# First expert product in 64-row halves instead of 128-row tiles, in a two-layer mixture-of-experts kernel

### Which function is being tuned?

```python
    for e in range(NUM_EXPERTS):                     # 8 experts, D_FF = 512, N_EMBD = 128
        expert_mask = jnp.any(top_idx == e, axis=-1)
        h = jax.nn.relu(flat_x @ W1[e] + b1[e])      # first product
        y = h @ W2[e] + b2[e]                        # second product
        w = router_weights[:, e] * expert_mask.astype(x.dtype)
        final_output = final_output + y * w[:, None]
...
    x = x + 0.5 * _L0_ffn_ref(_layernorm(x, axis=-1), ...)
    x = x + _L0_attn_ref(_layernorm(x, axis=-1), ...)
    x = x + 0.5 * _L0_ffn_ref(_layernorm(x, axis=-1), ...)
```

### Which lines change?

Each product of the first kind is given as two products with 64 moving columns each, that write to the two halves of the same 128 columns of the bank. Every half has its own weight loads: 24 products and 24 loads per tile in place of 12 and 12. The order inside a half is as before, the second product and all waits stay.

```diff
                 e = expert(u, j)
                 x_hi, x_lo = xT[u % 3][:, 0, j * P:(j + 1) * P], xT[u % 3][:, 1, j * P:(j + 1) * P]
+                half = P // 2
                 for c in range(CH):
-                    o = up_ps[q % 3][:, c * P:(c + 1) * P]
                     hi, lo = (w1_s[h][c][:, bass.ds(e, P)] for h in range(2))
-                    mm(o, hi, x_hi, start=True, stop=False)
-                    mm(o, hi, x_lo, start=False, stop=False)
-                    r = mm(o, lo, x_hi, start=False, stop=True)
+                    for k in range(2):
+                        o = up_ps[q % 3][:, c * P + k * half:c * P + (k + 1) * half]
+                        n = slice(k * half, (k + 1) * half)
+                        mm(o, hi, x_hi[:, n], start=True, stop=False)
+                        mm(o, hi, x_lo[:, n], start=False, stop=False)
+                        r = mm(o, lo, x_hi[:, n], start=False, stop=True)
                 r.then_inc(e_up, 1)
```

### Where does the old version spend its time?

One profiled execution on the slowest core, in us unless ns is written; L12 is line 12 of the kernel. 1 busy time (PEld: TensorE's weight loads), 2 busy tenths in 40 slices (PEclk: granted clock), 3 DMA queues, 4 the chain that ended last, 5 costly groups with the idle time before them and its releaser, 6 DMA issues.

```text
span 290.4 us, 8180 instructions
## 1 busy us (share of the span) xinstructions
PE 256.8 (88%) x2842; PEld 237.0 (82%) x2842; DVE 130.5 (45%) x603; ACT 131.3 (45%) x289; POOL 133.4 (46%) x165
## 2 busy tenths in 40 slices
PE   4699898899999999999999999999999999999000
PEld 4136898899978999799988999799999999999000
DVE  4658955546341279125762179224551141142420
ACT  4435663265457363654656353653653343332000
POOL 7365073556473540756146550755156530550550
PEclk9999999999999999999999999999999999999655
DMA  6995089842471227322292225422292384222220
GB/s 213 345 309 173 0 137 233 167 133 74 111 183 55 56 75 130 110 83 66 62 184 75 67 73 113 128 66 77 61 200 85 82 166 127 75 75 75 90 72 9
DMA packets 61787, 33.48 MB, mean 115 GB/s; under 512 B 33267, under 2 KB 57652, under 8 KB 61750
## 3 DMA queue, kind: packets, MB, share of 16 engines
q1 hardware_dynamic: 56454, 22.47, 32.1%
q0 software_dynamic: 4096, 8.40, 10.1%
q10 hardware_dynamic: 1200, 2.10, 2.2%
HBM read 10.54 MB, written 15.07 MB: 88 GB/s over the span
## 4 chain that ended last, share of the span: by engine, by line
PE 61%; DVE 11%; issue 8%; POOL 8%; DMA 6%; ACT 3%; POOLq 1%; SPq 0%; ACTq 0%
PE bank L1161 26%; PE bank L1140 6%; PE bank L1142 6%; PE bank L1141 6%; POOL back L528 5%; PE bank L1094 4%; DMA back<-y_rows,slot_i 3%; PE bank L1186 3%; DMA wqkv_top<-in_L_attn_Wqkv 3%; ACT w_raw L622 1%; PE bank L1067 1%; PE bank L1207 1%; PE bank L1201 1%; PE bank L1192 1%; PE bank L1199 1%
## 5 line engine op out<-in xcount | busy, mean ns | idle before, releaser
L1161 PE MATMUL bank<-w_s,h_s 128*128 128x128 f32 (+1 forms) x960 | 133.2, 282 | 2.7 <-DVE y_sb L874 2.6
L1161 PEld LDWEIGHTS bank<-w_s,h_s 128*128 128x128 f32 x960 | 116.9, 192 | 5.2 <-issue 4.6
L610 ACT ACTIVATE h_s<-bank 128x512 f32<-128x512 f32 x120 | 71.2, 593 | 77.9 <-PE bank L1142 74.2
L515 POOL DMA_INDIRECT x_rows<-x_s,slot_i x64 | 64.1, 1001 | 77.8 <-issue 69.5
L528 POOL DMA_INDIRECT back<-y_rows,slot_i x64 | 60.9, 952 | 68.0 <-issue 39.1
L1140 PE MATMUL bank<-xT,w_s 128*128 128x128 f16 x480 | 86.8, 219 | 0.1
L1142 PE MATMUL bank<-xT,w_s 128*128 128x128 f16 x480 | 86.8, 219 | 0.0
L1141 PE MATMUL bank<-xT,w_s 128*128 128x128 f16 x480 | 86.8, 219 | 0.0
L1140 PEld LDWEIGHTS bank<-xT,w_s 128*128 128x128 f16 (+1 forms) x480 | 47.8, 100 | 2.2 <-issue 1.2
L1141 PEld LDWEIGHTS bank<-xT,w_s 128*128 128x128 f16 (+1 forms) x480 | 46.9, 98 | 2.0 <-issue 1.3
L1142 PEld LDWEIGHTS bank<-xT,w_s 128*128 128x128 f16 (+1 forms) x480 | 46.9, 98 | 0.0
(11 more groups left out here) (126 smaller groups left out, 233.1 us busy)
## 6 DMA issues: line engine op xcount, KB each, us to landing
y_rows<-y_sb SPq DMA_DIRECT2D x56, 128.0 KB, 1.9
w_raw<-in_L_ffn_W ACTq DMA_DIRECT2D x2, 1024.0 KB, 7.5
w_s<-in_L_ffn_W SPq DMA_DIRECT2D x8, 256.0 KB, 5.3
x_rows<-nought SPq DMA_DIRECT2D x2, 960.0 KB, 8.6
res<-in_L_attn_x SPq DMA_DIRECT2D x4, 256.0 KB, 7.4
x_rows<-x_s,slot_i POOLq DMA_INDIRECT x64, 2.3
back<-y_rows,slot_i POOLq DMA_INDIRECT x64, 2.5
out<-res SPq DMA_DIRECT2D x3, 256.0 KB, 2.2
```

The source lines that it names most:

```text
L515: g.indirect_dma_start(x_rows[u % ROOMS], bass.IndirectOffsetOnAxis(ap=slot_i[:, l, c, t:t + 1], axis=0), x_s[:, t, :, :].rearrange("p h d ...
L610: s.activation(h_s[:, q % 3, :], up_ps[q % 3][:, :], ACT.Relu).then_inc(e_hi, 1)
L1161: r = mm(o[:, 0:D], h_s[:, q % 3, c * P:(c + 1) * P], w2_s[c][:, bass.ds(e, D)], start=(c == 0), stop=(u > 0 and j < E and c == CH - 1), s ...
```

### What were the times without the change?

| | |
|---|---|
| median of 2 runs | 290.4 us (290.05 to 290.76) |
| profiled execution, span | 290.4 us, 8180 instructions |
| PE (TensorE matmuls) | 256.8 us busy, 88% of the span, 2842 instructions |
| PEld (TensorE weight loads) | 237.0 us busy, 82%, 2842 instructions |
| DVE, ACT, POOL | 130.5, 131.3, 133.4 us busy: 45%, 45%, 46% |
| first product, L1140, L1141, L1142 | 480 matmuls each, mean 219 ns of one |
| second product, L1161 | 960 matmul records, mean 282 ns of one |
| chain that ended last | PE 61%, DVE 11%, issue 8%, POOL 8%, DMA 6%, ACT 3% |

### Faster or slower?

New time over old: 1.0187, so slower.

The kernel takes 295.57 us (294.6 and 296.54) where it took 290.4: the ratio is estimated at 1.0187, with a 95% interval of 1.0095 to 1.0279 (the plain quotient of the two medians is 1.0178). It is slower, by an amount whose interval reaches past 2%.

A forecast was written before the change was run, and what follows sets the result against it. The prediction took TensorE to bound the kernel: 0.01 to 0.06 us more a tile over 120 tiles gives 1 to 7 us, likeliest 3.5, so 294 us, between 290 and 304.

The forecast's parts named there:

- 3.5 us of longer stream: First products over 120 tiles: 0.01 to 0.06 us more a tile, 1 to 7 us in all, likeliest 3.5 us.
- TensorE bounds the kernel, so a change goes into the time almost one for one.: TensorE between 160 and 240 us: at most 0.63 us of 40 idle, so first-product changes reach the time almost fully.
- 24 products at 28 to 30 ns, 0.67 to 0.72 us a tile.: First product of a tile: 24 halves at 28 to 30 ns, 0.67 to 0.72 us in place of 0.66.
- The reason for 28 to 30 ns: First product: load and product almost equally long, overlapping imperfectly, as f32 products show: 99 ns at 8 columns, 119 at 128.
- The columns, the waits and the second product stay.: Whole tile path: columns, waits and second product unchanged, nothing shortens it; chance 0.02 of faster by over 2%.
- a queue that can't keep up, 34 ns a product, 309 us: TensorE's queue, 48 instructions a tile: 34 ns a product, 0.16 us more a tile, about 309 us; slower overall had chance 0.35.

### Why the prediction's total held, and which of its steps did not

The prediction named 294 us, 290 to 304; the kernel took 295.57 us, and 1.0187 times the time before. The main cause is that a product of half the columns is not half as long, and that a short last product leaves more of the following f32 weight load uncovered. The first adds about 28 ns to every tile, 128 rows of one expert (24 products at 29.1 ns in place of 12 at 55.9, means of the starts with the gaps left out), 3.3 us over 120 tiles. The second adds 28 ns, by the medians, to the first f32 record behind it (193 ns in place of 165; a f32 product is recorded as two); in the 97 tiles that stand directly before a second product that is 2.3 us by the busy time of the f32 records. Each part was seen by itself: with all products halved but the last one of the tile the kernel took 1.0105 times the time before (1.0069 to 1.0141), with that last product alone halved 1.0111 times (1.0048 to 1.0175).

That the total held is in part luck. The forecast was 3.5 us of longer stream and nothing else. The stream did grow by 3.3 us, but three terms that stood at nothing in the prediction's sum came with it: the first f32 records and the gaps, together 3.4 us more, and the waits that TensorE had anyway, 3.3 us less. They cancel.

The sum in the two profiled executions, in the stretch from the first to the last first product, 242.3 and 245.8 us:

| | us |
|---|---|
| 24 products at 29.1 ns for 12 at 55.9, 120 tiles | +3.3 |
| gaps inside the first product | +0.7 |
| first f32 record of the second product (133.2 to 135.5 us busy) | +2.3 |
| first f32 record of routing or attention behind a tile, 27 to 28 ns in 14 tiles | +0.4 |
| waits of TensorE that vanish: 2.6 to 0 for `y_sb`, 1.7 to 1.0 for `w_raw` | -3.3 |
| sum, beside the measured +3.4 (3.44 before rounding) | +3.4 |

- *TensorE bounds the kernel, so a change goes into the time almost one for one.* Half right. TensorE is busy 39.37 to 40.00 us of 40 in the stretches from 160 to 240 us before, and 39.67 to 40.00 after. But TensorE also waited, 2.6 us for `y_sb` (VectorE's copy of a second product) and 1.7 for `w_raw` (ScalarE's result that the attention transposes), and the longer stream filled such waits first. They took back 3.3 of 6.7 us. With pieces of 96 and 32 columns, where a tile's stream is 0.82 us, both waits are gone, and the kernel took 304.2 us in its one run, where the sum without that had said 309 or more.

- *24 products at 28 to 30 ns, 0.67 to 0.72 us a tile.* The number was right, 29 ns and 0.70 us, but by luck, as its reason below was not. It sits just above the floor of 25 to 28 ns that products of 8 to 32 columns show. The Trainium skill, "TensorE: Matmul & The Clock Gate", section "Back-to-back issue gap", gives columns / 2.4 + 2.5 ns for a product by itself at the warm clock, an estimated 55.8 and 29.2 ns for 128 and 64; this trace agrees, with 55.9 and 29.1 at a granted clock of 1.00. The same section puts a stream of load and product pairs of 128 columns at about 81 ns; here each pair takes 56 ns, its load hidden, and the measurement decides.

- *The reason for 28 to 30 ns: load and product are almost equally long and don't overlap perfectly, as f32 products of 8 and 128 columns show (99 and 119 ns).* This step failed. Those two numbers were averages over eight records, and the difference lies in the first of the eight alone: 165 ns with 128 columns behind a f16 product, 31 ns with 8 columns behind a f32 product, in the rows that were read. The others are 112 ns apart at 128, at 8 and at 1 column. Eight f32 records of one column in the kernel before (timeline, start us, us), from the start of L1201 to the next row:

```profile
195.41 1.03 PE L1201 MATMUL bank<-a_rstd,pairs 128*128 128x1 f32 x8
196.31 0.22 PE L1140 MATMUL bank<-xT,w_s 128*128 128x128 f16 x1
```

  They take 0.90 us, 112 ns each, for one column, so it is not the columns that make such a record that long, but most likely its weight load; with 256 columns, where a record takes 216 ns, it is the columns. And 64 f16 columns take 29 ns because of the columns: with pieces of 96 and 32 columns the products took 42 ns, and 28, 25 and 25 ns, so with a load in front of each product 25 to 28 ns are possible, and 56, 42 and 29 ns for 128, 96 and 64 columns lie on one line with 2 to 2.5 ns for every product, whatever its length.

- *The columns, the waits and the second product stay.* This step failed too: the second product did not stay. From the start of the last f16 product to the second f32 record it takes 56 + 165 = 221 ns when that product has 128 columns, 29 + 193 = 222 with 64, and 26 + 192 = 218 with 32. The product in front makes no difference to that sum; the f32 product does. Where the f32 product behind a tile has 8 columns the sum is 140 ns before the change and 141 after (56 + 84, 29 + 112), and with 256 columns 328 and 328 (56 + 272, 29 + 299). With the first f32 weight load recorded from the start of the last f16 product on, what fits all three is one f32 load of about 110 ns from that start, and behind it the time of the f32 record itself (31 ns with 8 columns, 112 with 128, 216 with 256): an estimate from these rows. So shortening the last product of a tile saves the kernel nothing, and its other half is all extra. The same averages that misled the step above, 0.79 and 0.95 us for eight records, had this in them: the first of the eight, read alone, would have shown it.

- *Against it: a queue that can't keep up, 34 ns a product, 309 us.* It did not come true as a rule, but it is there in small. Gaps over one and a half times the usual distance are found 21 times in 2760 after the change (4 in 1320 before), all of them in the last three of the 15 tiles of a unit, whose expert comes from a register. One such tile after the change (timeline), and the instructions of L1145 that TensorE's queue works out addresses with (duration ns min/median/max, first and last start us):

```profile
215.21 0.19 PE L1144 MATMUL bank<-xT,w_s 128*128 128x64 f16 x1
215.29 0.19 PE L1145 MATMUL bank<-xT,w_s 128*128 128x64 f16 x1
```
```profile
L1145 PEldq ALU_OP  x224: 32/32/36, 44.1 to 269.3; - x112
```

  The low weights' product starts 80 ns after the one before it, at the place where its address is worked out, 32 ns a step. The number of these steps is the same before and after; only a queue that runs 24 short products in the same time has less slack to hide them. With pieces of 96 and 32 columns, 34 ns apart on average, such gaps add less than 0.1 us, which fits. That the steps are the cause of the gaps is read from their place, not tried. The gaps cost 0.9 us after and 0.2 before.

What is open: the difference between the kernel with all products halved and the one with the last product whole (1.0182 to 1.0187 beside 1.0105) is 2.2 to 2.4 us, as large as the f32 part, but the intervals overlap. The sum is of one execution each: a second trace of the kernel after the change has a stretch of 247.1 us in place of 245.8, with 0.9 us of the wait for `y_sb` in it, and the rows of the sum, the waits above all, are uncertain by about that much; the traced execution before was itself some 2 us above the median. With the last product alone halved the one trace has a stretch only 0.8 us longer (243.1 us), while over all its runs the kernel took 1.1% more (0.5 to 1.8%); one trace does not settle that.

### What carries over to other kernels?

Halving the moving columns of a product is not free even where its weight load stays hidden: every product paid 2 to 2.5 ns of its own here, and below 64 columns it soon got no shorter (25 to 28 ns at 8 to 32 columns, each with its own load). Before cutting a product, look at what loads its weights next: a short product in front of an f32 product leaves more of that load bare, and a long one placed last hides more of itself behind it (tried with 32 to 128 columns). And subtract the waits that a bounding engine still has (3.3 of 4.3 us were filled here) before a sum of lengthenings is turned into a time.

### What did the runs show of the hardware?

- The record of a f32 product with 128x128 weights takes 112 ns in a stream, with 128, 8 or 1 moving columns (216 with 256); a f16 product of 8 to 32 columns with 128x128 weights 25 to 28 ns, about a quarter. The Trainium skill, "TensorE: Matmul & The Clock Gate", section "LDWEIGHTS (loading the stationary operand)", gives weight columns / 1.2, an estimated 107 ns for 128; the 112 ns of the f32 records lie near it. Its section "Weight-path perf modes — Fast Weight Load (FWL) and DoubleRow" has a faster load on for 128 weights of a type other than FP32; that f16 loads are the quick ones here agrees with it.
- A change of columns in one product moved the time of the next instruction of another type: 28 ns per tile, seen only in the first f32 record (165 to 193 ns with 128 columns, 84 to 112 with 8, 272 to 299 with 256), and back to 165 ns as soon as one product of 128 columns stood between.
